# A two-layer graph network: where four small transfers are issued and awaited, and the order of one node pass

## What was changed

The three copies that zero `aggT`, `degree` and `lists` go from ScalarE's queue at the end of `prepare` to SyncE's queue at the start of `node_pass_one`. The buffer that Q is stored from (`qs`) and its semaphores (`q_out`) outlive the node pass, and the wait for its stores moves to SyncE's start in the edge pass. The load of the loop counts goes from the start of `edges_two` into `node_pass_two`, and its buffer moves with it. In `node_pass_two` the hidden layer's pieces are 320 and 320 columns, each in a PSUM bank of its own, in place of 128 and 512; the first update goes ahead of chunk 1's hidden layer, and a chunk's row is turned ahead of the update of the same step. The variant for unsorted input, which this input doesn't take, gets the same waits.

```diff
 def prepare(nc, d, m, ps, sm):
...
-            act.wait_ge(s.zeros_ready, 1)
-            act.wait_ge(sm.x_in[NC - 1], 16)
-            act.dma_start(tiles(m.aggT[:, :]), over_tiles(m.zeros[:, 0:H], [P, NT, H])).then_inc(sm.zeroed, 16)
-            act.dma_start(tiles(m.degree[:, :]), over_tiles(m.zeros[0:2, 0:H], [2, NT, H])).then_inc(sm.zeroed, 16)
-            act.dma_start(tiles(m.lists[:, :].bitcast(F32)), over_tiles(m.zeros[0:3 * NB, 0:H], [3 * NB, LC // 2 // H, H])).then_inc(sm.zeroed, 16)
             act.wait_ge(s.first_used, 9)
...
 def node_pass_one(nc, d, m, ps, sm):
...
         @block.sync
         def _(sp):
+
+            sp.dma_start(tiles(m.aggT[:, :]), over_tiles(m.zeros[:, 0:H], [P, NT, H])).then_inc(sm.zeroed, 16)
+            sp.dma_start(tiles(m.degree[:, :]), over_tiles(m.zeros[0:2, 0:H], [2, NT, H])).then_inc(sm.zeroed, 16)
+            sp.dma_start(tiles(m.lists[:, :].bitcast(F32)), over_tiles(m.zeros[0:3 * NB, 0:H], [3 * NB, LC // 2 // H, H])).then_inc(sm.zeroed, 16)
             for k in range(NC):
                 u = k % 2
                 wait(sp, s.p_moved, k + 1)
                 sp.dma_start(chunk_rows(d.p_table, k), tiles(b.p[u][:, :])).then_inc(s.p_out[u], 16)
                 wait(sp, s.low, k + 1)
-                sp.dma_start(chunk_rows(d.q_split, k), tiles(b.qs[u][:, :], 3 * H)).then_inc(s.qs_out[u], 16)
+                sp.dma_start(chunk_rows(d.q_split, k), tiles(m.qs[u][:, :], 3 * H)).then_inc(sm.q_out[u], 16)
             for u in range(2):
                 sp.wait_ge(s.p_out[u], 16 * NC // 2)
-                sp.wait_ge(s.qs_out[u], 16 * NC // 2)
...
+def parts_stored(eng, sm):
+
+    for u in range(2):
+        eng.wait_ge(sm.q_out[u], 16 * NC // 2)
...
 def edges_one_fast (sync)
+        parts_stored(sp, sm)
         turns(sp, G // 2, turn)
...
 def node_pass_two(nc, d, m, ps, l):
...
-        slices = [(512, CW - 512), (0, 512)]
+        HC = CW // 2
+        slices = [(0, 0), (512, HC)]
...
-            sp.wait_ge(s.loops_out, 16)
+                if k == 4:
+                    sp.wait_ge(s.loops_out, 16)
+                    sp.dma_start(tiles(l.loops[:, :], 1), d.loops_row[0:N].rearrange("(c p) o -> p c o", p=BH), allow_slow_non_contiguous=True).then_inc(s.loops_in, 16)
+            sp.wait_ge(s.loops_in, 16)
...
-                for part, (c, n) in enumerate(slices):
+                for part, (to, c) in enumerate(slices):
                     wait(pe, s.mid_ready, 2 * (k - 1) + part + 1)
-                    at = slice(k * CW + c, k * CW + c + n)
-                    out = pre_ps[:, c:c + n]
+                    at = slice(k * CW + c, k * CW + c + HC)
+                    out = pre_ps[:, to:to + HC]
...
             for k in range(-2, NC + 3):
 
+                if k == -1:
+                    update(0)
                 if there(k - 3):
                     project(k - 3)
...
-                if there(k + 1):
-                    update(k + 1)
                 if there(k - 3):
                     turn_row(k - 3)
+                if 0 < k + 1 < NC:
+                    update(k + 1)
...
-                for part, (c, n) in enumerate(slices):
+                for part, (at, c) in enumerate(slices):
                     wait(act, s.pre_ps, 2 * k + part + 1)
-                    act.activation(b.mid[k % 2][:, c:c + n], pre_ps[:, c:c + n], ACT.Silu, bias=m.ub1_col[:, :]).then_inc(s.mid_ready, 1)
+                    act.activation(b.mid[k % 2][:, c:c + HC], pre_ps[:, at:at + HC], ACT.Silu, bias=m.ub1_col[:, :]).then_inc(s.mid_ready, 1)
...
 def edges_two_fast (sync, vector)
-        sp.dma_start(tiles(b.loops[:, :], 1), d.loops_row[0:N].rearrange("(c p) o -> p c o", p=BH), allow_slow_non_contiguous=True).then_inc(s.loops_in, 16)
...
-        dve.wait_ge(s.loops_in, 16)
```

More of the change, by code:

```diff
@@ L409, in node_pass_one @@
     with ExitStack() as ctx:
-        s = signals(nc, ctx, "n1", NORM + " normed relued h_kept hT_ps hT_moved pq_ps p_moved high rest mid low p_out*2 qs_out*2")
+        s = signals(nc, ctx, "n1", NORM + " normed relued h_kept hT_ps hT_moved pq_ps p_moved high rest mid low p_out*2")
         nb = norm_buffers(nc, ctx, "n1")
-        b = buffers(nc, ctx, "n1", h=([P, CW], F32, 2), p=([P, CW], F32, 2), rest=([P, CW], F32, 2), qs=([P, 3 * CW], BF16, 2))
+        b = buffers(nc, ctx, "n1", h=([P, CW], F32, 2), p=([P, CW], F32, 2), rest=([P, CW], F32, 2))
         hT_ps = ps[:, 0:2, :].rearrange("p b c -> p (b c)")
@@ L415, in node_pass_one @@
         q_ps = [tiles(pq[:, 0:2 * CW], 2 * H)[:, :, H:] for pq in pq_ps]
-        parts = [[tiles(b.qs[u][:, :], 3 * H)[:, :, n * H:(n + 1) * H] for n in range(3)] for u in range(2)]
+        parts = [[tiles(m.qs[u][:, :], 3 * H)[:, :, n * H:(n + 1) * H] for n in range(3)] for u in range(2)]
         block = ctx.enter_context(nc.Block())
@@ L501, in p_and_high @@
                 wait(act, s.p_moved, k + 1)
-                wait(act, s.qs_out[u], 16 * (k // 2))
+                wait(act, sm.q_out[u], 16 * (k // 2))
                 act.activation(parts[u][0], q_ps[u], ACT.Copy).then_inc(s.high, 1)
@@ L553, in _, with edges_one_fast @@
                     transposes(k + 2)
-def edges_one_fast(nc, d, m, ps, s, b):
+def parts_stored(eng, sm):
+    for u in range(2):
+        eng.wait_ge(sm.q_out[u], 16 * NC // 2)
+def edges_one_fast(nc, d, m, ps, sm, s, b):
     z_ps = [ps[:, 0, :], ps[:, 1, :]]
@@ L860, with edges_one_general @@
            " acc_zeroed divided below powered out_ready out_done")
-def edges_one_general(nc, d, m, ps, s, b):
+def edges_one_general(nc, d, m, ps, sm, s, b):
     acc = d.acc
@@ L886, in tile @@
             scatter_tile(pool, s, b, t, acc)
+        parts_stored(pool, sm)
         pool.wait_ge(s.acc_zeroed, 16)
@@ L952, in branch, with edges_one @@
         block.vector(both(4))
-def edges_one(nc, d, m, ps):
+def edges_one(nc, d, m, ps, sm):
     with ExitStack() as ctx:
@@ L965, in edges_one @@
         bg = general_buffers(nc, ctx, "e1g", at_dst=([P, 3 * H], BF16), p_src=([P, H], F32), attr=([P, P], F32), z=([P, P], F32))
-        branch(nc, m, m.fits, edges_one_fast(nc, d, m, ps, s, b), edges_one_general(nc, d, m, ps, sg, bg))
+        branch(nc, m, m.fits, edges_one_fast(nc, d, m, ps, sm, s, b), edges_one_general(nc, d, m, ps, sm, sg, bg))
 def node_pass_two(nc, d, m, ps, l):
@@ L974, in node_pass_two @@
         s = signals(nc, ctx, "n2", "x_in*4 pre_ps mid_ready new_ps y_ready normed gammaed biased x1_ready x1_out*3 relued hT_ps hT_moved wh_ps wh_moved"
-                    " ws_out*3 row_ps row_moved row_out*2 loops_out padded split_ps split firsts first_ps located near ok_ready ok_ps judged factored scaled")
+                    " ws_out*3 row_ps row_moved row_out*2 loops_out loops_in padded split_ps split firsts first_ps located near ok_ready ok_ps judged factored scaled")
         sa = signals(nc, ctx, "n2a", "measured aggregated spread rooted shifted")
@@ L1570, in average @@
             wait(dve, s.averaged, k)
-            dve.tensor_tensor(b.own_share[:, :], b.own_weight[u][:, :], cols(b.loops, 2 * k, 2), ALU.mult).then_inc(s.shared, 1)
+            dve.tensor_tensor(b.own_share[:, :], b.own_weight[u][:, :], cols(l.loops, 2 * k, 2), ALU.mult).then_inc(s.shared, 1)
             wait(dve, s.shared, k + 1)
@@ L1694, in edges_two @@
     with ExitStack() as ctx:
-        s = signals(nc, ctx, "e2", "s_src_in*2 own_in*2 window_in*2 loops_in out_done*2 idx_ready gathered*4 spread placed located moved relued bent"
+        s = signals(nc, ctx, "e2", "s_src_in*2 own_in*2 window_in*2 out_done*2 idx_ready gathered*4 spread placed located moved relued bent"
                     " valued hot_ready summed own_scored own_weighed shared totalled inverted averaged below powered above out_ready passed")
         b = buffers(nc, ctx, "e2", s_src=([P, BN], F32, 2), own=([BH, 2 * WT], F32, 2),
-                    x1=([BH, 2 * H], F32, 2), loops=([BH, 2 * NB], F32),
+                    x1=([BH, 2 * H], F32, 2),
                     own_score=([BH, 2], F32, 2), own_bent=([BH, 2], F32, 2), own_weight=([BH, 2], F32, 2), own_share=([BH, 2], F32),
@@ L1736, in program @@
                     src_c=([P, G * SUB], F32), dst_c=([P, G * SUB], F32), rel_c=([P, G * SUB], F32), bucket=([P, G * SUB], BF16),
-                    vals3=([P, 3 * G * SUB], BF16), ends=([P, 2 * G * SUB], BF16), slots=([P, G * SUB], F32))
-        sm = signals(nc, ctx, "all", f"x_in*{NC} zeroed")
+                    vals3=([P, 3 * G * SUB], BF16), ends=([P, 2 * G * SUB], BF16), slots=([P, G * SUB], F32), qs=([P, 3 * CW], BF16, 2))
+        sm = signals(nc, ctx, "all", f"x_in*{NC} zeroed q_out*2")
         prepare(nc, d, m, ps, sm)
         node_pass_one(nc, d, m, ps, sm)
-        edges_one(nc, d, m, ps)
-        l = buffers(nc, ctx, "late", at_node=([P, NB * TB], F32), to_row=([P, NB * TB], I32))
+        edges_one(nc, d, m, ps, sm)
+        l = buffers(nc, ctx, "late", at_node=([P, NB * TB], F32), to_row=([P, NB * TB], I32), loops=([BH, 2 * NB], F32))
```

## The computation

```python
h = relu(layernorm(x))                                  # first node pass
m = silu(concat(h[src], h[dst], edge_attr) @ W1 + b1) @ W2 + b2
agg = segment_sum(m, dst)                               # first edge pass
h_new = silu(concat(h, agg) @ U1 + ub1) @ U2 + ub2      # second node pass
x = x + layernorm(h + h_new) * gamma + beta
h = relu(layernorm(x))
Wh = h @ W
e = exp(-leaky_relu(Wh[src] @ a_src + Wh[dst] @ a_dst)) # second edge pass
h_prime = segment_sum(e * Wh[dst], src) / segment_sum(e, src)
x = x + elu(h_prime)
```

## Baseline

| what | value |
|---|---|
| median of three runs | 2002.73 us (1998.62 to 2004.56) |
| profiled execution, its own time | 2005.29 us |
| its span | 2003.5 us |
| busy shares PE, PEld, DVE, ACT, POOL | 84%, 71%, 76%, 56%, 70% |
| gathers of the first edge pass (line 588) | 832, 807.0 us busy, 282.7 us idle before them, 265.7 of it "issue" |
| 1400 to 1700 us, in the second edge pass | PE busy 278.36, POOL 226.52, granted clock 0.97 |
| first store of P issued | 52.57 us |

### Its profile

The page is one execution under the profiler, slowest core; times in us unless marked ns, Lnnn a source line. Parts: engine busy times, 40 slices in busy tenths (PEclk is TensorE's granted clock), DMA queues, the critical chain, the costliest instruction groups (busy, mean ns, idle before and its releaser), DMA issues. The chain is left out here.

```text
span 2003.5 us, 51296 instructions
## 1 busy us (share of the span) xinstructions
PE 1677.1 (84%) x12732; PEld 1424.2 (71%) x12732; DVE 1517.5 (76%) x4297; ACT 1127.9 (56%) x2495; POOL 1404.6 (70%) x1434
## 2 busy tenths in 40 slices
PE   3968888888888887888788888749999998998997
PEld 2456666666676666666666655549898898988987
DVE  7657777777777777777777757728887887877886
ACT  2533444443444344344444435738898898988986
POOL 1467777777777777777777745747777777777774
PEclk9968889998988899899989888769999999999999
DMA  6454444444444444444444432346666656666663
GB/s 178 138 151 136 127 130 135 135 134 136 134 124 134 130 136 137 134 137 136 120 134 135 134 91 70 94 112 166 166 171 161 177 153 162 172 164 160 174 162 99
DMA packets 223122, 279.55 MB, mean 140 GB/s; under 512 B 66953, under 2 KB 174635, under 8 KB 223075
## 3 DMA queue, kind: packets, MB, share of 16 engines
q1 hardware_dynamic: 171769, 184.92, 32.2%
q0 software_dynamic: 43424, 90.09, 17.6%
q10 hardware_dynamic: 7883, 4.02, 0.8%
HBM read 256.56 MB, written 18.31 MB: 137 GB/s over the span
## 5 line engine op out<-in xcount | busy, mean ns | idle before, releaser
L588 POOL DMA_INDIRECT e_gathered<-p_table,e_idx x832 | 807.0, 970 | 282.7 <-issue 265.7
L1420 POOL DMA_INDIRECT all_hT<-w_table,e_idx x525 | 500.0, 952 | 174.1 <-issue 152.8
L1456 PE MATMUL ps<-all_hT,all_h 128*125 128x129 f32 x3300 | 416.0, 281 | 45.4 <-DVE all_h L1554 44.8
L1456 PEld LDWEIGHTS ps<-all_hT,all_h 128*125 128x125 f32 x3300 | 393.1, 193 | 62.4 <-DVE all_h L1554 57.9
L687 ACT ACTIVATE e_silu<-e_z 128x512 f32<-128x512 f32 x208 | 130.9, 629 | 518.3 <-DVE e_z L713 518.3
L1554 DVE SCALAR_TENSOR_TENSOR all_h<-all_iota,late_at_node,ps 128x250 f32<-128x250 f32 x800 | 324.8, 468 | 103.6 <-ACT ps L1500 101.7
L600 PE MATMUL ps<-e_one,e_silu 128*128 128x42 f32 x1664 | 231.5, 291 | 173.2 <-ACT e_silu L687 129.0
L646 PEld LDWEIGHTS ps<-all_w,e_attr 128*128 128x128 f32 x1664 | 312.3, 221 | 63.9 <-DMA e_attr<-in_attrT 15.1
L600 PEld LDWEIGHTS ps<-e_one,e_silu 128*128 128x128 f32 x1664 | 208.1, 196 | 209.7 <-ACT e_silu L687 151.6
L646 PE MATMUL ps<-all_w,e_attr 128*128 128x128 f32 x1664 | 336.8, 327 | 15.0 <-DMA e_window<-q_split 15.0
L1489 ACT ACTIVATE all_aggT<-e_s_src,all_hT 128x250 f32<-128x250 f32 x725 | 295.6, 490 | 49.3 <-DMA all_hT<-w_table,e_idx 42.8
(11 more groups left out here) (243 smaller groups left out, 2147.2 us busy)
## 6 DMA issues: line engine op xcount, KB each, us to landing
e_attr<-in_attrT SPq DMA_DIRECT2D x104, 512.0 KB
all_h<-w_table SPq DMA_DIRECT2D x150, 198.0 KB
e_window<-w_table SPq DMA_DIRECT2D x150, 198.0 KB
e_rel<-edge_rows SPq DMA_DIRECT2D x104, 252.0 KB
e_gathered<-p_table,e_idx POOLq DMA_INDIRECT x832
all_hT<-w_table,e_idx POOLq DMA_INDIRECT x525
e_window<-q_split SPq DMA_DIRECT2D x208, 31.5 KB
q_split<-n_qs SPq DMA_DIRECT2D x10, 480.0 KB, 3.0
```

The costliest lines, as they stand in the source:

```text
L588: pool.indirect_dma_start(b.gathered[u][:, j * H:(j + 1) * H], None, d.p_table[:, :], bass.IndirectOffsetOnAxis(ap=b.idx[u][:, j:j + 1], a ...
L1420: pool.indirect_dma_start(b.rows[a][:, t * WT:(t + 1) * WT], None, d.w_table[:, :], bass.IndirectOffsetOnAxis(ap=b.idx[a][:, t:t + 1], axi ...
L1456: ins = pe.matmul(sums_ps[u][:, h, :], b.hot[a % 2][:, t * BN + h * BH:t * BN + (h + 1) * BH], b.rows[a][:, t * WT:t * WT + AW], start=(a ...
```

## Expected

GpSimd's back-to-back row gathers were taken to bound both edge passes, and latency the node passes and joints. Gains of 7 + 3 + 3 + 4 + 7 = 24 us took 2002.7 to 1979 us, range 1970 to 1991.

## On the chip

Change in run time: -1.0%.

The changed kernel takes 1983.36 us (median of four runs, 1979.97 to 1983.56) against 2003.64 us before (four runs, 1998.62 to 2006.02): a ratio of 0.990, 95% interval 0.9883 to 0.9916, or 20.3 us less. The profiled execution's span is 1981.6 us, 21.9 us less than the 2003.5 us of before.

The account below looks back on a forecast made before the run.

Parts of the forecast that it names:

- zero copies: Before the first node pass: with the copies on SyncE, VectorE's 8.26 us idle falls to about 1.3; 7 us gained.
- Q's stores: Before the first edge pass: the first gather reads only P, so the barrier needn't await Q's last store; 3 us gained.
- earlier first update: Start of the second node pass: the first update goes ahead of the next hidden layer; 3 us gained.
- row turned earlier: Second node pass, steady state: TensorE's waits for the moved row, 3.7 us over seven turns, go; 4 us over ten chunks.
- loop counts: Second edge pass: loaded earlier, they no longer precede the first window's issue, and GpSimd's 7.38 us index wait goes; 7 us.
- even pieces: Second node pass: the even pieces were expected to move little.
- The loss that was named: Second node pass: if the loop counts' small packets hold the queue, up to 9.5 us come back, giving 1988 us.
- the way to slower: Second edge pass: TensorE's granted clock falls from 0.97 to 0.85, costing 39 us and ending at 2018; slower given 0.02.

Follow-up runs that it names:

- run 7: No follow-up run: "run" is a verb here; in the changed kernel's trace TensorE ran 7 of 50 pairs of products at 1.06 to 1.22 us.

## Looking back

### Why the prediction came out near, and which step failed

The forecast was 24 us of gain from five terms: 7 for the zero copies, 3 for Q's stores, 3 for an earlier first update, 4 for the row turned earlier, 7 for the loop counts. Measured were 20.3 us between medians. The main cause of the gain is that two slow transfers no longer stand ahead of work that waits for them: the zero copies, whose issue held a barrier, so that VectorE started 7.3 us later, and the load of the loop counts ahead of the second edge pass's first windows, which made GpSimd stand still for 7.38 us. Put back alone, the copies moved VectorE's start by 7.4 us and the load made GpSimd stand still for 6.57 us again. Part of the nearness is luck: of the 21.9 us between the two traces, 2.1 fell in the first node pass, which was not in the forecast and where TensorE happened to run 7 of 50 pairs of products at 1.06 to 1.22 us in place of 11, and the others at 0.60 to 0.70, while the first edge pass took 1.2 us back; and a term of 4 us that found nothing was small beside the sum.

**Zero copies: 7 us forecast, 7.3 us found.** Before, ScalarE was held 10.83 us in the issue of the second copy and the barrier waited for it, with VectorE idle for 8.26 us; after, it was idle for 1.03 us. The issue before the change (timeline):

```profile
21.14 10.83 ACTq L255 DMA_DIRECT2D all_degree<-all_zeros  x1
```

With the copies put back alone, VectorE's first work came at 34.34 us again in place of 26.91. On SyncE's queue the copies were issued by 39.5 us, and the first store of P came at 45.2 in the changed kernel's trace. In the one trace where it came sooner, at 43.33 us, it took 1.97 us to issue in place of 0.40, and that node pass was the shortest of all, 64.4 us.

**Loop counts: 7 us forecast, 5 to 7 us found; the size was right, the cause of the wait was not.** With this load put back alone, the second edge pass took 684.8 us in place of 678.0, and its 22nd gather, the first of the second bucket, came 32.60 us after the first in place of 26.33. Ahead of the first windows on SyncE's queue it delays TensorE's first product from 5.6 to 13.3 us after the pass's first gather. GpSimd doesn't feel that for one bucket: its first 21 gathers take 26 us. Then it needs the row buffers that TensorE's sums of the first bucket's first part set free. In the kernel before these sums ended at 1348.87 us and GpSimd, idle for 7.38 us, went on at 1349.67; in the changed kernel they ended at 1329.04 us, 25.45 us after the first gather, just in time. The prediction said that GpSimd waited for indices, as the profile names it; but the indices of that gather had been written by 1342.34 us, and by the code it also waits for the sums. The lines of the kernel before, the indices and then the sums:

```profile
1342.15 0.19 ACT L1469 ACTIVATE e_idx<-late_to_row 128x6 int32<-128x6 int32 x1
...
1346.51 2.36 PE L1456 MATMUL ps<-all_hT,all_h 128*125 128x129 f32 x20
```

In all three traces with the long wait (the kernel before, the load put back, and the load issued late from ScalarE's queue) GpSimd went on 0.80 us behind the end of these sums, and 7.1 to 8.7 us behind the indices. Why the load cost is shown too: issued first thing from ScalarE's queue and awaited at its first use, it left the pass at 676.7 us, while issued late from there and awaited ahead of the first bucket, it held VectorE for 14.56 us and the pass took 687.6 us. The cost was in who stood behind the load. The trace's whole 9.2 us for this pass is more than the 6.8 us that undoing the load takes back, and in three other kernels with the same second edge pass it took 679.8 to 681.4 us, so some 2 to 3 us of either number are scatter.

**Q's stores: 3 us forecast, 2.1 us found.** From the issue of Q's last store to the first gather it was 5.87 us before and is 3.78 to 3.80 us in each of the seven traces with the wait moved. The term was right in kind and 0.9 us too large. What remains is 2.65 us from that issue to ScalarE's first work behind the barrier (4.73 before), and 1.14 us for the indices up to the gather, as before. This wait was not undone by itself.

**The earlier first update: 3 us forecast, some 2 us found, together with the even pieces, of which little was expected.** The pass as a whole gained 2.4 us, of which its old order, put back, took 1.7 us again; five traces with the new order took 116.4 to 117.6 us, the two with the old one 119.2 and 119.9. The update that stood at 13.05 us after the pass's first product now stands at 8.94. Little of these 4.1 us is left in the steady state, where the stores of x come about 1 us sooner than with the old order; another 1 us came at the end of the pass. Which part of the new order brought either was not tested.

**The row turned earlier: 4 us forecast, nothing found.** This is the step that failed. The wait that it was read from is gone indeed: TensorE waited 3.7 us over seven chunks for ScalarE's move of the row, and in the changed kernel this remains of it (waits in a stretch of seven chunks: total us, times, longest):

```profile
PE ps L1085 <- ACT n_row L1172: 0.8, 1, 0.8
```

But a chunk takes 7.66 us as before; and with the old order put back alone, the 3.7 us of waits were there again and a chunk took 7.67. TensorE and ScalarE were not what set the turn. GpSimd and VectorE hand each other the norms in a ring: root of the second norm (1.17 us), bias (1.53), GpSimd's wait for VectorE's variance of the first norm (0.73), root of the first norm (1.62), the power (1.17), the scaling (1.26), and the wait for VectorE's variance of the second norm (0.17 to the next root); these add up to 7.65 us. With the bias cut to one tile in five, 0.45 us, and nothing else changed, the stores of x came 6.8 to 7.0 us apart and the pass took 110.0 us, 7.5 us less. The prediction took a wait that it saw for the wait that counts; busy shares alone didn't tell the ring apart (over 23 us of the steady state before, TensorE 21.60 us, GpSimd 20.09, VectorE 19.57, ScalarE 19.29), but its members, added up from the timeline, would have.

The loss that was named, 9.5 us if the small packets held the queue in the node pass, stayed away: one store took 4.73 us to issue, and the next came on time. So did the way to slower, a lower clock of TensorE in the second edge pass: the granted clock from 1400 to 1700 us was 0.98, and 0.97 before.

The two stretches in which no gain was forecast, the first node pass (2.1 us less) and the first edge pass (1.2 us more), scatter by more than that over eight traces: 64.4 to 74.2 us and 1083.4 to 1088.3 us.

### What to carry to other kernels

Look at what stands behind a slow transfer, on its queue and at its wait: a load of 24 KB cost 5 to 7 us because the first windows stood behind it, cost as much or more when it was issued late and one engine awaited it a bucket early, and nothing that shows when it was issued beside the windows and awaited at its use. Ahead of a barrier, ask which engine is still issuing. And before a wait is removed from a pipeline, measure the turn and look for the ring whose members add up to it; a wait outside that ring can go without a trace in the time.

### What the runs showed of the hardware

In the second node pass a small operation of VectorE ended with a large one of GpSimd. The shift of 128x5 elements took 1.09 us where it started inside GpSimd's bias and ended within 0.02 us of the bias's end (1254.11 and 1254.09 us), and 0.15 us where the bias was cut and already over. The Trainium skill, "SBUF — State Buffer", section "Who interferes with whom", says that a VectorE instruction with two inputs in SBUF contends with a GpSimd instruction that reads SBUF. Section "SBUF: two separate sides" of the same page of the Trainium skill says that whichever starts first has the shared ports for the whole instruction. The trace agrees with both, with 1.09 us against 0.15.

The load of 24.4 KB, in runs of 4 bytes, took 16.15 us from its issue on ScalarE's queue to VectorE's release; in the kernel before, P's stores of 320 KB landed in a median of 3.7 us.

The first node pass took between 64.4 and 74.2 us in eight traces whose work in it is the same but for where the copies are issued. TensorE's products of 256 columns take about 1 to 1.22 us a pair early in the pass and 0.60 to 0.70 us later, and the length goes with the number of slow pairs among the fifty: 64.4 and 64.5 us with 2 of them, 67.1 with 7, 69.1 twice with 11, 69.7 with 12, 71.7 with 16 and 74.2 with 21, some 0.5 us for each. The granted clock stands at 1.00, the 2.4 GHz level, in the profile's rows for both stretches (40 to 60 and 60 to 100 us of the kernel before), so that column doesn't show the difference. Why the faster pace comes sooner in one execution than in another stays open; the lengths lie 9.8 us apart, which is the reason to read a part of 2 us from marks within a trace.
